# VectorE's per-head and per-block work divided among the quads; GpSimd's step tiles go to VectorE and ScalarE

## What was changed

GpSimd makes no step tiles. VectorE makes the last tile of quads 6 and 7, right before the masks of that quad; ScalarE makes the other 30. The five operations of join come behind the masks of quads 1 to 4, where all of them came behind quad 1. Statistics come in two halves behind quads 5 and 6 and their moments behind quad 7 of the next block's head 0 (all behind quad 2 before). The root and the two halves of the layer norm come behind quads 5, 6 and 7 of head 1 (all behind quad 6 of head 0 before); ScalarE's square root and the store of the block move to head 1 too. After the last head all of it still follows in one piece.

```diff
-    LEAVE_AT, JOIN_AT, STATS_AT, NORM_AT = 0, 1, 2, 6
-    OWN = (1, 4, 7)
+    ROOT_AT = 3
+    OWN = (6, 7)
...
-        def on_gpsimd(n, k, j):
+        def on_vector(n, k, j):
             return n >= H - 1 and j == QJ - 1 and k in OWN
...
-                if h == 0 and b:
+                if h == 1 and b:
                     store(sp, b - 1)
...
-                    if on_gpsimd(n, k, QJ - 1):
-                        jt = k * QJ + QJ - 1
-                        pool.wait_ge(s_in[h % 2], (n // 2 + 1) * 16)
-                        pool.wait_ge(neg_ready, g + 1 - AHEAD)
-                        pool.tensor_scalar(step[:, g % AHEAD, :, QJ - 1], strips(s_bc[:, h % 2]),
-                                           net.s_less[:, jt:jt + 1, h], -1.0, ALU.is_gt, ALU.mult)\
-                            .then_inc(own_step, 1)
...
-                    if h == 0 and b and k == NORM_AT:
+                    if h == 1 and b and k == ROOT_AT:
                         deviation(b - 1)
...
-                if on_gpsimd(n, k, QJ - 1):
+                if on_vector(n, k, QJ - 1):
+                    jt = k * QJ + QJ - 1
+                    dve.wait_ge(s_in[h % 2], (n // 2 + 1) * 16)
+                    at_least(dve, neg_ready, g + 1 - AHEAD)
+                    dve.tensor_scalar(step[:, g % AHEAD, :, QJ - 1], strips(s_bc[:, h % 2]), net.s_less[:, jt:jt + 1, h],
+                                      -1.0, ALU.is_gt, ALU.mult).then_inc(own_step, 1)
                     dve.wait_ge(own_step, own_steps(g + 1))
...
-                    if n and k == LEAVE_AT:
-                        leave(n - 1)
-                    if n and k == JOIN_AT:
-                        join(n - 1, *heads[n - 1])
+                    if n:
+                        before = heads[n - 1]
+                        if k == 0:
+                            leave(n - 1)
+                        if k == 1:
+                            factor(n - 1, *before)
+                        if k == 2:
+                            total(n - 1)
+                        if k == 3:
+                            quotient(n - 1)
+                        if k == 4:
+                            residual(n - 1, *before)
                     if h == 0 and b:
-                        if k == STATS_AT:
-                            statistics(b - 1)
-                        if k == NORM_AT:
-                            norm(b - 1)
+                        if k in (5, 6):
+                            statistics(b - 1, range((k - 5) * 4, (k - 4) * 4))
+                        if k == 7:
+                            moments(b - 1)
+                    if h == 1 and b:
+                        if k == 5:
+                            root(b - 1)
+                        if k in (6, 7):
+                            norm(b - 1, range((k - 6) * 4, (k - 5) * 4))
```

More of the change, by code:

```diff
@@ L1167, in words @@
             return m.rearrange("p r j i -> p (r j i)").bitcast(U32)
-        def on_gpsimd(n, k, j):
+        def on_vector(n, k, j):
             return n >= H - 1 and j == QJ - 1 and k in OWN
         def own_steps(g):
-            return sum(on_gpsimd(i // nq, i % nq, QJ - 1) for i in range(g))
+            return sum(on_vector(i // nq, i % nq, QJ - 1) for i in range(g))
         def store(sp, b):
@@ L1266, in _ @@
                         jt = k * QJ + j
-                        if not on_gpsimd(n, k, j):
+                        if not on_vector(n, k, j):
                             last = act.activation(step[:, g % AHEAD, :, j], strips(s_bc[:, h % 2]), ACT.Sign,
@@ L1332, in leave @@
                     dve.tensor_tensor(u[:, t], u[:, t], sums[:, :, :, 0], ALU.add).then_inc(left, 1)
-            def join(n, b, h):
-                c = Steps(dve, joined, n * JOINS)
+            def factor(n, b, h):
                 dve.wait_ge(left, (n + 1) * 2 * PARTS)
                 dve.wait_ge(exps, 4)
[L1339 to L1347, removed]
+                dve.tensor_tensor(u[:], u[:], net.ab[:, b * IT:(b + 1) * IT, h]
+                                  .rearrange("p t (s o) -> p t s o", o=1).broadcast_to([P, IT, 2, FH]), ALU.mult)\
+                    .then_inc(joined, 1)
@@ new lines, in total @@
+            def total(n):
+                dve.wait_ge(joined, n * JOINS + 1)
+                dve.tensor_tensor(u[:, :, 0], u[:, :, 0], u[:, :, 1], ALU.add).then_inc(joined, 1)
+                dve.wait_ge(joined, n * JOINS + 2)
+                dve.reciprocal(rd[:], u[:, :, 0, FO]).then_inc(joined, 1)
+            def quotient(n):
+                dve.wait_ge(joined, n * JOINS + 3)
+                dve.tensor_tensor(u[:, :, 1, 0:FO], u[:, :, 0, 0:FO],
+                                  rd[:].rearrange("p (t o) -> p t o", o=1).broadcast_to([P, IT, FO]), ALU.mult)\
+                    .then_inc(joined, 1)
@@ L1348, in join @@
+            def residual(n, b, h):
                 if h == 0:
                     dve.wait_ge(x_in, (b + 1) * 16)
-                c.join()
+                dve.wait_ge(joined, n * JOINS + 4)
                 mine = xblk[b % 2][:, :, h * FO:(h + 1) * FO]
[L1352 to L1357, removed]
+                dve.tensor_tensor(mine, mine, u[:, :, 1, 0:FO], ALU.add).then_inc(joined, 1)
@@ L1358, in statistics @@
+            def statistics(b, tiles):
                 dve.wait_ge(joined, (b + 1) * H * JOINS)
+                for t in tiles:
+                    dve.bn_stats(stats[:, t], xblk[b % 2][:, t]).then_inc(chain, 1)
+            def moments(b):
+                dve.wait_ge(chain, b * NORM + IT)
                 for t in range(IT):
[L1360 to L1363, removed]
@@ L1365, in norm @@
-            def norm(b):
+                    dve.bn_aggr(mv[:, t], stats[:, t]).then_inc(chain, 1)
+            def root(b):
                 c = Steps(dve, chain, b * NORM + 2 * IT)
@@ L1376, in norm @@
                 c.step(dve.tensor_tensor(r1[:], r1[:], rs[:], ALU.mult))
-                c.join()
-                for t in range(IT):
+            def norm(b, tiles):
+                dve.wait_ge(chain, (b + 1) * NORM)
+                for t in tiles:
                     x = xblk[b % 2][:, t]
@@ L1437, in _ @@
                             values_lo(first_unit[n + 1] + k // 7)
-                    if n and k == LEAVE_AT:
-                        leave(n - 1)
-                    if n and k == JOIN_AT:
-                        join(n - 1, *heads[n - 1])
-                    if h == 0 and b:
-                        if k == STATS_AT:
-                            statistics(b - 1)
-                        if k == NORM_AT:
-                            norm(b - 1)
+                    if n:
[10 more added lines that the diff above has]
+                            residual(n - 1, *before)
+                    if h == 0 and b:
+                        if k in (5, 6):
[7 more added lines that the diff above has]
+                            norm(b - 1, range((k - 6) * 4, (k - 5) * 4))
             end = len(heads) - 1
             leave(end)
-            join(end, *heads[end])
-            statistics(nib - 1)
-            norm(nib - 1)
+            factor(end, *heads[end])
+            total(end)
+            quotient(end)
+            residual(end, *heads[end])
+            statistics(nib - 1, range(IT))
+            moments(nib - 1)
+            root(nib - 1)
+            norm(nib - 1, range(IT))
         @blk.tensor
```

## What the kernel has to compute

```python
Wh = jnp.einsum('nd,hdo->nho', x, W)
s_i = jnp.einsum('nho,ho->nh', Wh, a_src)
s_j = jnp.einsum('nho,ho->nh', Wh, a_dst)
e = jax.nn.leaky_relu(s_i[:, None, :] + s_j[None, :, :], 0.2)
mask = (adj.at[idx, idx].set(1.0) != 0)[:, :, None]
attention = jax.nn.softmax(jnp.where(mask, e, -jnp.inf), axis=1)
x = _layernorm(x + jnp.einsum('ijh,jho->iho', attention, Wh).reshape(n, 256))
```

## The kernel as it stood

| | |
|---|---|
| median of 3 runs | 2463.2 us (2462.28 to 2467.4) |
| profiled execution | 2465.84 us, span 2464.1 us |
| busy over the span | PE 2299.6 (93%), VectorE 1847.2 (75%), ScalarE 968.4 (39%), GpSimd 279.2 (11%) |
| busy in 2140 to 2260 us, of 120 | PE 106.68, VectorE 112.08, ScalarE 102.90, GpSimd 58.56 |
| granted TensorE clock, 2140 to 2260 us | 0.96 |

### Profiler output for the unedited kernel

The page is one execution under the profiler, slowest core; times in us unless marked ns, Lnnn a source line. Parts: engine busy times, 40 slices in busy tenths (PEclk is TensorE's granted clock), DMA queues, the critical chain, the costliest instruction groups (busy, mean ns, idle before and its releaser), DMA issues. The chain is left out here.

```text
span 2464.1 us, 50255 instructions
## 1 busy us (share of the span) xinstructions
PE 2299.6 (93%) x18445; PEld 2042.5 (83%) x18445; DVE 1847.2 (75%) x3874; ACT 968.4 (39%) x1078; POOL 279.2 (11%) x102
## 2 busy tenths in 40 slices
PE   8999997999999999999999999799976788989886
PEld 7888886888888888887888888688865788989886
DVE  5888886466666666667666766688867899998997
ACT  4444443100000000002455555100019898889884
POOL 0000001000000000000011111000000034436452
PEclk9999998999999999999999999899988999999998
DMA  6787884000000000101656565233341031211200
GB/s 189 244 260 244 250 261 147 17 18 10 9 17 9 18 9 9 43 0 46 201 185 211 180 204 175 68 91 98 98 141 32 10 104 35 78 55 46 85 20 18
DMA packets 240703, 242.42 MB, mean 98 GB/s; under 512 B 11878, under 2 KB 238504, under 8 KB 240552
## 3 DMA queue, kind: packets, MB, share of 16 engines
q1 hardware_dynamic: 240552, 240.47, 31.4%
HBM read 206.80 MB, written 33.62 MB: 98 GB/s over the span
## 5 line engine op out<-in xcount | busy, mean ns | idle before, releaser
L839 PE MATMUL ps<-S,hi 128*128 128x512 f32 x1984 | 705.2, 398 | 9.5 <-DVE lo L604 9.5
L1000 DVE SCALAR_TENSOR_TENSOR acc<-ps,node,acc 128x256 f32<-128x256 f32 x1024 | 444.3, 479 | 238.5 <-PE ps L1065 208.7
L1459 PE MATMUL ps<-V,m_pos 128*128 128x130 f16 x4096 | 506.7, 224 | 94.8 <-DVE m_neg L1319 88.4
L841 PE MATMUL ps<-S,lo 128*128 128x256 f32 x2048 | 571.1, 281 | 0.0
L1268 ACT ACTIVATE step<-s_bc,s_less 128x1024 int8<-128x1024 f32 x473 | 495.1, 1134 | 37.6 <-DVE m_neg L1319 37.6
L1461 PE MATMUL ps<-V,m_neg 128*128 128x130 f16 x4096 | 506.2, 225 | 0.0
L1459 PEld LDWEIGHTS ps<-V,m_pos 128*128 128x128 fp8e5 x4096 | 411.7, 101 | 103.7 <-DVE m_neg L1319 103.7
L839 PEld LDWEIGHTS ps<-S,hi 128*128 128x128 f32 x1984 | 374.3, 189 | 94.9 <-issue 5.9
L1461 PEld LDWEIGHTS ps<-V,m_neg 128*128 128x128 fp8e5 x4096 | 407.8, 100 | 0.0
L1065 PE MATMUL ps<-w2hi,HT_lo 128*128 128x512 f32 x1024 | 398.4, 389 | 0.0
L1065 PE MATMUL ps<-w2lo,HT_hi 128*128 128x512 f32 x1024 | 398.4, 389 | 0.0
(11 more groups left out here) (161 smaller groups left out, 1887.5 us busy)
## 6 DMA issues: line engine op xcount, KB each, us to landing
raw<-in_adj_t SPq DMA_DIRECT2D x256, 512.0 KB, 4.4
mask<-m SPq DMA_DIRECT2D x128, 128.0 KB, 2.8
raw<-mask SPq DMA_DIRECT2D x128, 128.0 KB, 2.1
M<-mask SPq DMA_DIRECT2D x32, 512.0 KB, 4.4
x<-xn SPq DMA_DIRECT2D x48, 256.0 KB, 5.2
w2raw<-in_w SPq DMA_DIRECT2D x32, 256.0 KB, 2.9
xr<-x SPq DMA_DIRECT2D x32, 256.0 KB, 3.9
s_bc<-s_rows SPq DMA_DIRECT2D x16, 512.0 KB, 3.8
```

The costliest lines, as they stand in the source:

```text
L839: pe.matmul(ps[:, bank, :], hi[:, k % RING, j, part], S[:, jt, :], start=go, stop=False)
L841: last = pe.matmul(ps[:, bank, 0:D], lo[:, k % RING, j, part], S[:, jt, 0:D], start=False, stop=False)
L1000: dve.scalar_tensor_tensor(acc[:, n], ps[:, n % 8, k * D:(k + 1) * D], node[:, n, ds(2 * q + k, 1)], acc[:, n], ALU.mult, ALU.add).then_in ...
L1459: pe.matmul(ps[:, t, 0:W2], m_pos[:, slot, t // 2, j, part].bitcast(F8), V[:, h, jt, 0].rearrange("p q f -> p (q f)"), start=go, stop=stop)
```

## Forecast, written ahead of the run

VectorE was taken to set the pace: its work per block sums to 136.9 us against 140.0, 3 us less. Three blocks give 9 us, the first block 1.5, total about 2452.5 us; predicted 2452, range 2438 to 2466.

## On the chip

The edit saved 1.8% of the run time.

The changed kernel takes 2420.55 us (median; 2419.6 to 2420.99) against 2464.01 us for the kernel before on the same chip: a ratio of 0.9821, 95% interval 0.9804 to 0.9838, so 43.5 us less. The forecast was 2452 us, with a range of 2438 to 2466.

What follows compares the result with a forecast made beforehand.

Steps and rivals of the forecast that it cites:

- plain heads lose time to join: Heads 2 and 3 of a block: join's single lump before quad 2's masks runs TensorE dry, losing 4.1 us a head.
- VectorE's sum as the floor: Attention blocks after the change: VectorE's summed work holds a head to 32.3 us and a block to 136.9, against 140.0.
- the own step: VectorE making a 1024-element tile itself, two a head: 1.2 us, 1.25 with its wait, 2.5 us a head.
- heads 0 and 1 hardly gain: The two heads with layer-norm work, 72.3 us together before, hardly gain; heads 2 and 3 do.
- the first block: First block of four heads: only its head 3 gains, giving 1.5 us.
- The other side: Slower, chance 0.14: own step over 1.7 us, or TensorE dry at head 1's quads 6 and 7; near 2472 us.
- ScalarE just below VectorE: In each head ScalarE makes 30 steps instead of 29 and should stay just less busy than VectorE.

## Looking back

### Why the prediction was right in the mechanism and wrong in the size

**The main cause.** Most of the 43.5 us comes from one place: the five operations that join a head's sums stood in one lump of about 3.5 us behind quad 1, right behind the emptying of PSUM, where TensorE had no further quad in hand. There TensorE stopped for 2.47 us, and in heads where VectorE had no other wait it then ran 3.23 us at half clock: 4.1 us of a 34.1 us head. With join alone divided, in all heads but head 0 of the second to fourth block, and nothing else changed, the kernel took 2427.9 us against 2464.9, 37.0 us less. With the lump left whole but moved from quad 1 to quad 4 in the same heads it took 2430.9 us, 34 us less: in the plain heads, 30.7 us in both runs, it was the place of the lump and not its length. By quad 4 VectorE, which needs 2.78 us for a quad's masks against TensorE's 30 / 8 = 3.7, has gained about 3 us in three quads (an estimate from these two figures), which hides most of it.

**The rest.** Dividing the rest too (join in head 0, statistics and layer norm, which also moved to head 1), with GpSimd's steps kept, gave 2419.6 us: some 8 us more than join alone; which of these parts gave them was not separated. Passing GpSimd's steps to VectorE and ScalarE gave nothing that can be measured: with the lumps in place the ratio to the kernel before was 1.0001 (0.9991 to 1.0011), and with the work spread the kernel took 2419.6 us with GpSimd's steps against 2420.6 without, and the two ratios to the kernel before overlap (0.9815 and 0.9821, each within 0.0018).

**Right: plain heads lose time to join.** The prediction said that they lose 4.1 us because join comes in one lump before quad 2's masks and TensorE runs dry. The two runs that divide or move join alone show this mechanism: plain heads fall from 33.6 and 34.2 us to 30.7. That the figure agrees with the 4.1 us seen in one head is in part luck: it was an average head of 33.9 us less 29.8 us of VectorE's work, which was 28.7 us by the terms below, and what taking the lump away gave back was 2.9 to 3.5 us.

**Wrong: VectorE's sum as the floor.** This is the step that failed. The prediction gave most of those 4.1 us back, since it held VectorE to 32.3 us a head and to 136.9 us a block; measured, the block takes 127.7. VectorE is indeed full (it waits 0.6 us in 360), so what failed is the size of the terms, in us:

| term per block | predicted | measured | over by |
|---|---|---|---|
| 8 own steps | 8 x 1.25 | 8 x 0.79 | 3.7 |
| 32 quads of masks | 32 x 2.86 | 32 x 2.78 | 2.6 |
| 4 leaves and joins | 4 x 6.9 | 4 x 6.47 | 1.7 |
| root and layer norm | 4.4 | 3.46 | 0.9 |
| statistics | 3.3 | 3.05 | 0.3 |

The measured ones are distances between starts in VectorE's timeline of the changed kernel: 2236.36 - 2235.57 = 0.79 us for a step and 2235.57 - 2232.79 = 2.78 for a quad's masks; a plain head of 30.29 us less two steps and eight quads leaves 6.47, and the heads of 33.34 and 33.75 us give the last two as what they take beyond it. For the masks and the emptying of PSUM (leave; 3.20 us where 3.4 were put) durations of single operations were added, while the start of one overlaps the end of the one before. The join's 3.5 us was read rightly from the lump; divided, its parts take 1.15, 0.85, 0.60 and 0.60 us, 3.20 in all.

**Wrong: the own step.** It was scaled almost in proportion, from 0.32 us for 256 elements to 1.2 us for 1024. It takes 0.75 us, and 0.79 from start to start. If both operations cost the same per element, about half of the 0.32 us does not grow with the size (an estimate from 0.32 and 0.79 us). The Trainium skill, page "VectorE: DVE Perf Modes", section "Mode 2×_2P", says that a float32 tensor-scalar operation from SBUF to SBUF can deliver two results a cycle. By the 0.96 GHz of that page's section "Specifications" that makes an estimate of 0.53 us for 1024 elements without a fixed part, and 1.07 at one a cycle; the trace's 0.75 us lies between and rules out the latter.

**Wrong: heads 0 and 1 hardly gain.** The two heads with the layer-norm work went from 72.3 to 67.1 us, since the same terms had made them too dear (two heads of 32.3 and 7.7 beside them). With join alone divided they already took 69.2 us.

**Wrong: the first block.** The prediction allowed it 1.5 us, for one head. Its three measured stretches went from 121.2 to 113.6 us: its heads too had join behind quad 1, and with join alone divided they took 114.0.

**The rivals.** The other side was put at an own step of over 1.7 us, or at TensorE running dry behind quads 6 and 7 of head 1 and losing its clock. The step took 0.79 us with its wait, and in head 1 TensorE did stop, for 3.1 us of 33.7 in all, but kept a granted clock of 1.00:

```profile
2184.00:2217.70 33.70, 30.56 (x512) 29.89 (x512) 33.32 (x69) 33.70 (x33) 0.00 (x0) 1.00 0.16 49
```

The 2472 us given to that side do not follow from its own terms: three blocks 4 us worse than the sum make 2464.5 us, and the first block would have to add 7.5 more.

**A reading that fell afterwards.** The trace before shows VectorE standing 3.60 us for GpSimd's slow step in two heads of the third and of the fourth block, and the chain that ended last runs through the masks that waited, so that the wait looked like what those heads lost. Giving that one step to VectorE removed the wait and left the time at 2464.9 us against 2464.95. The warning was in the same trace: the heads with that wait took 33.6 us, those without it 34.2. A second loop, TensorE's stop at join with its half clock, was as long, and took over: with GpSimd's steps gone and the lumps in place such a head took 34.3 us.

**What bounds it now.** In a plain head VectorE is busy 30.0, TensorE 30.1 and ScalarE 30.3 of 30.3 us; the heads with layer-norm work, 33.3 and 33.8 us, exceed that by VectorE's own added work. The prediction put ScalarE just below VectorE, and so it is: of their waits for each other in 360 us, all (2.0 us) are ScalarE's for VectorE. But ScalarE runs almost without a pause too: it was busy 119.97 of the 120 us from 2020 to 2140 us, and made 92 steps in 95.74 us, one every 1.04 us. Its 120 steps a block come to about 125 us of the 127.7, an estimate from that pace, so a shorter sum on VectorE could win less than 3 us a block before ScalarE sets the pace.

### What to carry to other kernels

Side work of an engine that feeds another costs next to nothing where the other has work in hand, and where it has none it can cost most of its length, with a fallen clock on top (here 2.47 and 1.6 us for a lump of 3.5); look for the first moment after a hand-over, and move the lump past it before dividing it or giving work to another engine. A wait on the chain is worth taking away only if the stretches without it are shorter. Add up an engine's work from start to start, not from the durations of single operations, and do not scale a short operation in proportion.

### What the runs showed of the hardware that was not expected

A stop of TensorE of 2.4 us was followed by 3.2 to 3.3 us at a granted clock of 0.50, so it cost 4 us rather than 2.4. But not each time: in heads 1 and 2 of the third and fourth block before, TensorE stopped as long at join (2.45 us from 2248.28 us on) and the clock stayed at 1.00 over the head. What decides it stays open.

GpSimd's step of 1024 elements took 3.70 us while VectorE read PSUM, and 4.0 to 11.8 us while VectorE made masks from SBUF; the one that started at 2220.08 us, under three quads of masks without a pause, ended only when VectorE had stood still from 2228.25 to 2231.85 us, about the 3.70 us that a step takes otherwise. The Trainium skill, page "SBUF — State Buffer", section "Who interferes with whom", says that VectorE instructions with two SBUF inputs contend with a GpSimd instruction that reads SBUF; section "SBUF: two separate sides" says that whichever starts first holds the shared ports for its whole instruction and blocks the other. That GpSimd is held up fits the trace; that VectorE would be does not: during GpSimd's next step, about 3.7 us long, VectorE finished four m_pos operations in 2.52 us instead of 1.67 and went on, so it lost 0.85 us and was not held for the whole step.
